# One copy of w2 in SBUF that is split where it lies, and a row scale from a sum on ScalarE

**Trace summary.** One profiled execution on the slowest core, in us unless ns is written; L12 is line 12 of the kernel. 1 busy time (PEld: TensorE's weight loads), 2 busy tenths in 40 slices (PEclk: granted clock), 3 DMA queues, 4 the chain that ended last, 5 costly groups with the idle time before them and its releaser, 6 DMA issues.

```text
span 558.0 us, 9301 instructions
## 1 busy us (share of the span) xinstructions
PE 474.6 (85%) x3140; PEld 297.5 (53%) x3140; DVE 424.8 (76%) x647; ACT 336.4 (60%) x624; POOL 183.6 (33%) x179
## 2 busy tenths in 40 slices
PE   2305535189999999999999999999999999999997
PEld 1202222137754776477647754775467546754863
DVE  2856568779989998988889889888979898834211
ACT  4878776658856676667666756675658575410110
POOL 5445251666751313131414141314141323020000
PEclk9965657559999999999999999999999999999999
DMA  7899799688967785777676847574949392921000
GB/s 241 215 195 219 183 252 189 140 189 209 172 143 151 158 144 129 154 140 142 126 157 122 161 118 165 122 160 115 150 78 184 94 153 76 168 73 37 20 1 38
DMA packets 220095, 79.27 MB, mean 142 GB/s; under 512 B 205584, under 2 KB 206224, under 8 KB 220048
## 3 DMA queue, kind: packets, MB, share of 16 engines
q1 hardware_dynamic: 220048, 78.68, 66.8%
HBM read 25.10 MB, written 4.26 MB: 53 GB/s over the span
## 4 chain that ended last, share of the span: by engine, by line
PE 61%; DVE 10%; DMA 8%; issue 6%; SPq 6%; ACT 5%; POOL 3%; DVEq 0%; POOLq 0%; ACTq 0%
PE psF L1126 8%; PE psF L1128 7%; PE psF L1127 7%; PE psF L1110 7%; PE psF L1111 6%; PE psF L1112 6%; PE psA L1057 4%; SPq L483 4%; PE ring L1040 3%; PE ring L1008 3%; DMA pt<-ph 3%; PE psM L1092 2%; DMA w1s<-w 2%; PE psF L1107 2%; PE psA L1067 2%
## 5 line engine op out<-in xcount | busy, mean ns | idle before, releaser
L1110 PE MATMUL psF<-x,w1s 128*128 128x256 f16 x448 | 122.3, 273 | 0.0
L1111 PE MATMUL psF<-x,w1s 128*128 128x256 f16 x448 | 122.1, 273 | 0.0
L1112 PE MATMUL psF<-x,w1s 128*128 128x256 f16 x448 | 122.1, 273 | 0.0
L688 ACT ACTIVATE pe<-ring,nmax 128x512 f32<-128x512 f32 x128 | 86.1, 679 | 17.2 <-DVE nmax L867 17.2
L1126 PE MATMUL psF<-w2h,hh 128*128 128x512 f16 x224 | 85.6, 382 | 0.9 <-DVE hl L973 0.9
L877 DVE SCALAR_TENSOR_TENSOR ph<-pe,ph 128x1024 f16<-128x1024 f32 x64 | 81.9, 1280 | 5.5 <-ACT ph L699 3.2
L867 DVE TENSOR_REDUCE nmax<-ring 128x2 f32<-128x1024 f32 x64 | 78.0, 1219 | 9.9 <-PE ring L1040 9.4
L1127 PE MATMUL psF<-w2h,hl 128*128 128x512 f16 x224 | 84.9, 379 | 0.0
L1128 PE MATMUL psF<-w2l,hh 128*128 128x512 f16 x224 | 84.9, 379 | 0.0
L699 ACT ACTIVATE ph<-pe 128x1024 f16<-128x1024 f32 x64 | 67.3, 1052 | 1.6 <-DMA pt<-ph 0.7
L747 ACT ACTIVATE hh<-psF 128x512 f16<-128x512 f32 x56 | 33.0, 590 | 57.7 <-PE psF L1112 57.5
(11 more groups left out here) (118 smaller groups left out, 860.3 us busy)
## 6 DMA issues: line engine op xcount, KB each, us to landing
stage<-in_w SPq DMA_DIRECT2D x42, 256.0 KB, 3.2
ct<-in_ctx SPq DMA_DIRECT2D x16, 256.0 KB, 3.0
xt<-in_x SPq DMA_DIRECT2D x16, 256.0 KB, 2.9
rows<-spare SPq DMA_DIRECT2D x32, 128.0 KB, 2.9
out<-res SPq DMA_DIRECT2D x16, 256.0 KB, 3.0
pt<-ph SPq DMA_TRANSPOSE x128, 3.2
hl<-in_c SPq DMA_DIRECT2D x1, 896.0 KB, 5.0
hh<-in_c SPq DMA_DIRECT2D x1, 256.0 KB, 5.7
```

Source lines behind the costliest of these rows:

```text
L688: act(pe[:, n % ESLOTS, k, :], bank(7 * p + 3 + i)[:, k, :], ACT.Exp, bias=nmax[:, n % 4, k:k + 1], accum_out=ssum[:, p % 4, col:col + 1]) ...
L1110: mm(o, w1s[:, 0, c, cols], xh, start=False, stop=False)
L1111: mm(o, w1s[:, 1, c, cols], xh, start=False, stop=False)
L1112: last = mm(o, w1s[:, 0, c, cols], xl, start=False, stop=(c == NC - 1))
```

**Timings so far.**

| What | Value |
|---|---|
| Median of 3 runs | 558.98 us (558.83 to 562.45) |
| The profiled execution | 560.13 us, its span 558.0 us |
| TensorE matmul busy | 474.6 us, 85% of the span |
| VectorE (DVE) busy | 424.8 us, 76% |
| ScalarE (ACT) busy | 336.4 us, 60% |
| GpSimd (POOL) busy | 183.6 us, 33% |
| DMA | 79.27 MB; the one hardware queue 66.8% of 16 engines' span |
| Mean granted TensorE clock | 0.926 of full speed |

**Computes.**

```python
# x, ctx: (32, 64, 512) f32; cross attention over 512 positions, then a feed-forward block
xn = layernorm(x)
q = einsum('oc,bcn->bon', Wq, xn) + bq          # 32 channels
k = einsum('oc,bcn->bon', Wk, ctx) + bk
v = einsum('oc,bcn->bon', Wv, ctx) + bv         # 64 channels
attention = softmax(einsum('bcn,bcm->bnm', q, k), axis=-1)
x = x + tanh(g_xattn) * (gamma * einsum('bcm,bnm->bcn', v, attention) + ctx)

xf = layernorm(x).reshape(2048, 512)
inter = xf @ c1_w.T @ c2_w.T                    # 1792 wide, in 56 blocks of 32
idx = argmax(inter.reshape(2048, 56, 32), -1) + 32 * arange(56)
h = relu(einsum('bkm,bm->bk', w1[idx], xf))     # one hidden unit of each block
out = einsum('bk,bkm->bm', h, w2t[idx])
x = x + tanh(g_ffn) * out
```

**Modification.** The w2 halves become one array `w2s` of 16 units, each of two f16 rows. Raw w2 unit u (f32, as large as both halves) is loaded once, into place u + 2, with no wait; the sum reads it there, and the split reads it there and writes place u. The high half of u therefore waits until unit u - 2, whose raw values lie in place u, is split. The staging buffer now serves w1 alone, with five slots. For the projected v, ACT sums absolute values (a new step `v_sum`) where DVE took the largest one, and the scale's constant is 32768 in the place of 8192. `c1_scale` states its wait for its input itself. All tables of beats (PAIR_*, TILE_*, WEIGHT_ITEMS) are replaced.

```diff
+VSC = 32768.0
-SLOTS = 6
+SLOTS = 5
+SPARE = 2
...
-        w2h, w2l = sb("w2h", [P, NU, N], F16), sb("w2l", [P, NU, N], F16)
+        w2s = sb("w2s", [P, NU + SPARE, 2, N], F16)
...
+        s_w2in = [sem(f"w2in{u}") for u in range(NU)]
...
+        def w2_raw(u):
+            return w2s[:, u + SPARE, :, :].rearrange("p h n -> p (h n)").bitcast(F32)
...
-            wloads = [(w1, u) for u in range(NU)] + [(w2, u) for u in range(NU)] * 2
             def load_weights(n):
-                if n < len(wloads):
-                    src, u = wloads[n]
+                u = n % NU
+                if n < NU:
                     if n >= SLOTS:
-                        wait_weights(eng, n - SLOTS)
-                    eng.dma_start(stage[:, n % SLOTS, :], src[u]).then_inc(s_w[n % SLOTS], 16)
+                        w1_split(eng, n - SLOTS)
+                    eng.dma_start(stage[:, n % SLOTS, :], w1[u]).then_inc(s_w[n % SLOTS], 16)
+                elif n < 2 * NU:
+                    eng.dma_start(w2_raw(u), w2[u]).then_inc(s_w2in[u], 16)
...
+            def v_sum(p):
+                eng.wait_ge(s_vps, p + 1)
+                wait(eng, s_att, p - 3)
+                wait(eng, s_vsum, p)
+                act(junk[:, 1, :], bank(7 * p + 2)[:, 0, :], ACT.Abs, saturate=False, accum_out=vsc[:, p % 4, 0:1]).then_inc(s_vsum, 1)
...
             def w2_sum(u):
-                n = NU + u
-                eng.wait_ge(s_w[n % SLOTS], 16 * (n // SLOTS + 1))
+                eng.wait_ge(s_w2in[u], 16)
                 eng.wait_ge(s_w1sum, NU)
                 wait(eng, s_w2mx, u)
-                act(junk[:, 0, :], stage[:, n % SLOTS, :], ACT.Abs, saturate=False, accum_out=w2max[:, u:u + 1]).then_inc(s_w2mx, 1)
+                act(junk[:, 0, :], w2_raw(u), ACT.Abs, saturate=False, accum_out=w2max[:, u:u + 1]).then_inc(s_w2mx, 1)
...
             def w2_high(u):
-                n = 2 * NU + u
-                eng.wait_ge(s_w[n % SLOTS], 16 * (n // SLOTS + 1))
+                eng.wait_ge(s_w2in[u], 16)
                 eng.wait_ge(s_gc, 7)
-                act(w2h[:, u, :], stage[:, n % SLOTS, :], ACT.Copy, scale=w2scale[:, u:u + 1]).then_inc(s_w2hi, 1)
+                if u >= SPARE:
+                    w2_split(eng, u - SPARE)
+                act(w2s[:, u, 0, :], w2_raw(u), ACT.Copy, scale=w2scale[:, u:u + 1]).then_inc(s_w2hi, 1)
...
             def v_scale(p):
-                eng.wait_ge(s_vps, p + 1)
+                eng.wait_ge(s_vsum, p + 1)
...
-                eng.tensor_reduce(v[:, 0:1], bank(7 * p + 2)[:, 0, :], AX_X, ALU.max, apply_absolute_value=True).then_inc(s_vsc, 1)
-                eng.wait_ge(s_vsc, 4 * p + 1)
-                eng.tensor_scalar(v[:, 1:2], v[:, 0:1], 1e-30, 1.0 / PSC, ALU.max, ALU.mult).then_inc(s_vsc, 1)
+                eng.tensor_scalar(v[:, 1:2], v[:, 0:1], 1e-30, 1.0 / VSC, ALU.max, ALU.mult).then_inc(s_vsc, 1)
...
-PAIR_AT = [0.09, 76.36, 141.33, 205.59, 270.19, 334.27, 397.69, 462.17, 525.17, 590.32, 654.26, 719.12, 782.29,
-        848.3, 911.67, 952.47]
+PAIR_AT = [15.07, 77.51, 122.8, 160.81, 197.75, 234.75, 271.48, 309.79, 347.39, 385.25, 422.75, 459.93, 496.93,
+        534.21, 571.03, 603.23]
...
-TILE_AT = [212.28, 325.18, 452.54, 581.58, 709.62, 838.57, 969.54, 1730.58]
+TILE_AT = [172.8, 251.77, 327.61, 403.22, 478.06, 551.21, 628.74, 1179.25]
```

More of the change, by code:

```diff
@@ L122 @@
-PAIR_TABLES = [PAIR_FIRST] + [PAIR_SECOND] + [PAIR_ITEMS] * 13 + [PAIR_LAST]
-PAIR_AT = [0.09, 76.36, 141.33, 205.59, 270.19, 334.27, 397.69, 462.17, 525.17, 590.32, 654.26, 719.12, 782.29,
-        848.3, 911.67, 952.47]
-TILE_FIRST = [(-22.23, "up", 0, 0), (-21.29, "up", 0, 1), (-20.81, "up", 1, 0), (-15.27, "up", 1, 1),
[8 rows of a table removed]
-              (45.35, "up", 13, 1), (46.86, "down", 0, 0), (49.77, "down", 0, 1), (54.18, "down", 0, 2),
-              (54.86, "relu", 6), (54.93, "down", 0, 3), (55.87, "down", 0, 4), (57.21, "down", 0, 5),
-              (57.68, "down", 0, 6), (58.44, "down", 0, 7), (58.6, "down", 0, 8), (60, "down", 0, 9),
-              (64.73, "down", 0, 10), (68.2, "down", 0, 11), (69.31, "h_low", 6), (69.39, "down", 0, 12),
-              (75.4, "down", 0, 13), (78.42, "down", 1, 0), (78.72, "down", 1, 1), (78.78, "down", 1, 2),
-              (81.16, "down", 1, 3), (83.72, "down", 1, 4), (89.46, "store", 0), (90.65, "down", 1, 5),
-              (91.55, "down", 1, 6), (92.13, "down", 1, 7), (97.26, "down", 1, 8), (99.19, "down", 1, 9),
-              (108.5, "down", 1, 10), (109.59, "send", 0), (110.94, "down", 1, 11), (117.72, "down", 1, 12),
-              (120.05, "down", 1, 13), (124.05, "store", 1), (138.69, "send", 1)]
@@ L165 @@
-TILE_LAST = [(-41.61, "up", 0, 0), (-32.32, "up", 0, 1), (-22.82, "up", 1, 0), (-22.78, "up", 1, 1),
[8 rows of a table removed]
-             (218.08, "h_low", 5), (229.65, "down", 0, 0), (236.03, "down", 0, 1), (237.07, "down", 0, 2),
-             (237.74, "down", 0, 3), (242.46, "up", 13, 1), (244.94, "relu", 6), (247.93, "down", 0, 4),
-             (251.47, "down", 0, 5), (253.55, "down", 0, 6), (261.21, "down", 0, 7), (283.71, "down", 0, 8),
-             (288.02, "down", 0, 9), (294.03, "down", 0, 10), (302.38, "h_low", 6), (308.39, "down", 0, 11),
-             (315.93, "down", 0, 12), (321.72, "down", 0, 13), (322.19, "store", 0), (324.93, "down", 1, 0),
-             (329.16, "down", 1, 1), (330.16, "down", 1, 2), (339.22, "down", 1, 3), (343.12, "down", 1, 4),
-             (360.67, "down", 1, 5), (364.18, "down", 1, 6), (369.42, "down", 1, 7), (369.78, "down", 1, 8),
-             (373.84, "down", 1, 9), (383.03, "down", 1, 10), (386.66, "down", 1, 11), (389.14, "down", 1, 12),
-             (391.08, "send", 0), (401.35, "down", 1, 13), (416.94, "store", 1), (424.78, "send", 1)]
@@ new lines @@
+PAIR_FIRST = [(-373.03, "power"), (-365.01, "ctx_high"), (-318.85, "stats"), (-258.8, "stats_sum"),
+              (-244.35, "load"), (-244.02, "ctx_low"), (-236.69, "xn"), (-230.23, "xn_high"), (-169.49, "xn_low"),
+              (-163.34, "proj_q"), (-147.38, "proj_k"), (-138.42, "q_high"), (-136.47, "q_low"),
+              (-121.8, "k_high"), (-110.47, "z_ctx"), (-82.97, "proj_v"), (-82.7, "k_low"), (-82.3, "v_sum"),
+              (-81.95, "z_add"), (-79.84, "energy", 0), (-76.72, "v_scale"), (-70.89, "v_high"),
+              (-64.08, "energy_max", 0), (-62.89, "energy_exp", 0), (-61.41, "v_low"), (-55.55, "p_high", 0),
+              (-42.63, "p_low", 0), (-38.09, "energy", 1), (-37.87, "turn_high", 0), (-36.14, "energy_max", 1),
+              (-33.46, "energy_exp", 1), (-29.11, "turn_v"), (-28.85, "p_high", 1), (-26.76, "energy", 2),
+              (-22.96, "energy", 3), (-22.24, "energy_max", 2), (-18.96, "p_low", 1), (-18.79, "energy_exp", 2),
+              (-5.65, "turn_high", 1), (-3.61, "energy_max", 3), (0.39, "turn_low", 0), (4.58, "energy_exp", 3),
+              (4.72, "p_high", 2), (16.73, "recip"), (17.05, "turn_low", 1), (27.48, "p_low", 2),
+              (43.35, "p_high", 3), (52.82, "recip_out"), (56.47, "p_low", 3), (57.32, "turn_high", 2),
+              (58.46, "turn_high", 3), (61.15, "turn_low", 2), (67.59, "turn_low", 3), (72.58, "recip_in"),
+              (75.05, "weigh_high"), (77.76, "weigh_low"), (80.7, "normed"), (80.85, "residual"),
+              (83.91, "res_stats"), (83.95, "res_sum"), (92.08, "res_power"), (92.73, "y_high"), (93.08, "y"),
+              (99.47, "y_low"), (103.37, "turn_x2"), (104.37, "rank"), (105.35, "rank_high"), (106.68, "rank_low"),
+              (106.91, "mask", 0), (107.66, "pick", 0), (112.47, "mask", 1), (115.1, "pick", 1),
+              (117.01, "mask", 2), (120.76, "pick", 2), (121.62, "mask", 3), (126.66, "pick", 3),
+              (134.99, "turn_mask")]
@@ new lines @@
+PAIR_SECOND = [(-92.38, "stats"), (-69.02, "stats_sum"), (-69.01, "power"), (-68.15, "ctx_high"),
+               (-65.75, "ctx_low"), (-65.7, "xn"), (-61.49, "xn_high"), (-58.98, "xn_low"), (-53.24, "proj_q"),
+               (-41.35, "z_ctx"), (-32.94, "q_high"), (-32.9, "proj_k"), (-29.65, "k_high"), (-19.29, "k_low"),
+               (-14.29, "q_low"), (-13.97, "proj_v"), (-13.86, "energy", 0), (-7.5, "energy_max", 0),
+               (-6.9, "v_sum"), (-5.28, "v_scale"), (-5.02, "energy_exp", 0), (-1.57, "v_high"), (0.56, "z_add"),
+               (0.61, "v_low"), (1.61, "p_high", 0), (2.07, "energy", 1), (2.2, "energy_max", 1),
+               (4.55, "energy_exp", 1), (7.4, "energy", 2), (9.34, "energy_max", 2), (10.26, "energy", 3),
+               (13.62, "p_low", 0), (15.33, "energy_max", 3), (15.38, "energy_exp", 2), (16.25, "p_high", 1),
+               (18.2, "turn_high", 0), (18.25, "turn_low", 0), (20.21, "p_low", 1), (20.37, "energy_exp", 3),
+               (26.93, "p_high", 2), (28.83, "load"), (28.88, "turn_high", 1), (29.11, "p_high", 3),
+               (30.2, "turn_low", 1), (30.23, "recip"), (33.05, "p_low", 2), (33.07, "turn_high", 2),
```

(115 more changed lines are left out.)

104 lines of the change are left out of this document (3 added, 101 removed), and 107 rows, old and new, of tables (TILE_FIRST, TILE_ITEMS, TILE_LAST, WEIGHT_ITEMS).

**Effect.** The kernel now needs 0.52% more time.

The changed kernel takes 562.57 us (median of 20 runs, 560.96 to 564.28), against 559.57 us before (median of 20 runs, 558.27 to 562.45). The ratio is 1.0052, 95% interval 1.0039 to 1.0065: slower by about 3 us, where 9 us less was forecast, so the forecast is off by 12 us. The execution profiled after took 560.96 us, its span 559.2 us; it is the fastest of the 20, so the two traces differ by less than the medians do.

The account below looks back on a forecast made before the run. The prediction took the opening as bound by a chain across DVE, ACT, POOL and one DMA queue, then TensorE as the limit. Less DMA traffic gave 558.98 - 9 = 550 us, v's scale nothing; range 538 to 562.

Parts of the forecast that it names:

- Two regimes: Whole kernel: TensorE limits from about 130 us on; before that, the chain through pairs 0 to 2 and the weights.
- the date of the first "up": End of the opening: only what brings the first wide-product matmul forward can move the kernel's end.
- The move of v's row scale from DVE to ACT: All 16 pairs: costs ACT 0.619 us and a 0.197 us read, spares DVE 0.689 us; given nothing.
- The guess that loads cost less queue time per byte than the average: Opening's DMA queue: loads probably cost less per byte than transposes, one reason to take 60% of 15.4 us.
- The term: Opening, first 130 us: 3.67 MB fewer loads save 15.4 us of DMA time, 60% counted: 9 us.
- The prediction's way to a slower kernel: Opening: delayed w2 splits or lagging DVE make first "up" or "down" 8 us later: 567 us; slower by over 1%: 0.13.

**Why the prediction was wrong.**

The kernel before takes 559.57 us and the changed one 562.57 us; 550 us was predicted, from 558.98 us less 9 us.

**What was right.** Two regimes: an opening until about 130 us in which TensorE is idle more than half of the time (busy 55.35 of 130 us before), and then a stretch in which it is the limit. Between 200 and 480 us TensorE is busy 279.98 of 280 us after the change, so mainly the date of the first "up" (the first matmul of the wide product, which ends the opening) moves the end. The move of v's row scale from DVE to ACT was given nothing, and neither order of steps shows a resolved effect: alone, in the old order, it gave a ratio of 1.0017 (0.9988 to 1.0045) to the kernel before, and with it taken out of the changed kernel 1.006 (1.0035 to 1.0085) was left beside 1.0052. (For v's own chain in the opening its rows add up to 0.619 + 0.197 - 0.689 = 0.13 us a pair, where it said about 0.2.) The guess that loads cost less queue time per byte than the average was right too: with 2.79 MB of loads less by 130 us the queue's share fell by 0.062 of 130 us, 8.1 us or 2.9 us a MB, where all bytes together cost 0.859 x 130 / 26.61 = 4.2 us a MB.

**The step that failed.** The prediction turned 3.67 MB less into 15.4 us of DMA time and counted 60% of it, 9 us, as time off the path. The term is zero, within what the runs resolve. With the second loads of w2 cut to an eighth, and every wait and order kept, the kernel took 560.48 us against 559.2 us (ratio 0.9989 to 1.0039, so a gain of 0.6 us at most), though the queue's share over the first 130 us fell from 85.9% to 79.7%; the changed kernel has 80.1%. With 14 loads of 256 KB put back into the changed kernel it took 562.67 us, as without them. A queue at 86% busy was not the limit, because hardly a step stood waiting for these loads: in the first 160 us of the kernel before, the one wait of a sum or split of w2 for the landing of its load is this (engine, line, what it waited for; total in us, times, longest):

```profile
ACT w2h L743 <- DMA stage<-in_w: 1.3, 1, 1.3
```

SyncE, which issues the transfers, waited 32.2 us in the first 130 us, 23.4 us of them for the split or the exponential that feeds a transpose of w1 or of the attention weights. The size of the saved traffic was also read a little high: by 130 us only 12 of the 14 loads had been issued (40 of 42), 3.15 MB and not 3.67 MB, and the changed kernel's queue moved 2.54 MB less. By 3.15 MB the term would have been about 8 us and not 9, which changes nothing in its failure.

**The step that was missing.** Raw w2 in SBUF has a price elsewhere: the staging buffer of w1 shrinks from six slots to five. The diff shows this and the prediction gave it no term. All DMAs are issued by SyncE in one order, so a load whose slot is not yet split holds up every transpose behind it. With five slots in place of six as the only change to the kernel before, it took 576.22 us against 560.2 us: 16 us. SyncE then stood at loads of w1 for 19.3 us between 12 and 52 us, against 0.9 us before; not all of that is added, as its waits of all kinds over the first 130 us grew from 32.2 to 45.0 us, and the first "up" came 16.4 us later. The Trainium skill, "DMA: Bandwidth & Descriptors", section "Anatomy of one DMA — SWDGE (gpsimd) path", says that a semaphore wait happens on the issuing sequencer ahead of the dispatch and not in the DMA engines. The section is on DMAs that GpSimd issues; here SyncE issues them, and this trace agrees: between 12 and 52 us the DMA engines are busy 0.69 of the time in the kernel with five slots, against 0.95 before, while SyncE stands at its loads.

**The main cause of the measured outcome.** The removed loads were worth nothing (560.48 us against 559.2 us with that traffic alone gone), and the lost staging slot costs 16 us in the old order, of which the new order wins back about 13. The whole change walked in the old order of steps took 575.49 us; in its own order it takes 562.57 us, and there SyncE stands at loads of w1 for 5.2 us between 12 and 52 us in place of 19.9. The prediction's way to a slower kernel was the new order, at 567 us. On this code the order is the remedy, and the wait that this way named, of a high half for the split two units earlier, does not appear in the changed kernel between 20 and 170 us. What the new order would do to the kernel before, with its six slots, was not tried.

**What stays open.** The last 3 us. They are neither the traffic nor the sum on ACT, by the runs above. They arise in the opening: three profiles of kernels with six slots in the old order (before; the loads cut short; the sum on ACT) date the first "up" at 126.6, 128.4 and 130.6 us, and three with five slots in the new order (changed; the loads put back; the maximum on DVE) at 131.2, 132.6 and 134.0 us, 4.1 us later in the mean. From there to the end the new order is 2.8 us shorter in the mean (428.6 against 431.4 us), for a reason that is not known. These are single executions, not the median ones, so the two do not add up to 3 us exactly.

The trace of the changed kernel shows a way for the opening. ACT sums all 14 units of w2 between 48.3 and 68.8 us, where before the sums were spread from 50.6 to 89.6 us. The attention output of pair 0 comes at 77.9 us where it came at 66.6 us. GpSimd's reduction over partitions, which needs all these sums, now stands ahead of the residual of pair 0 and of the layer norm of pair 2, for which ACT waits 4.12 us with steps of pair 1 behind it. The attention output of pair 1 then starts at 101.92 us where it started at 94.97 us. Its residual is only 2.8 us later (103.22 against 100.44 us), because before the change the same reduction stood in the way there. Its ranking, the last computation ahead of the first "up", ends 4.3 us later (126.43 against 122.15 us for the start of its last comparison), as DVE does more steps of pair 2 in between. That this is the rest is argued from the traces and was not tried, for example by moving the reduction in the list. With six slots in the new order pair 1 came no earlier (102.17 us), so the slot is an unlikely cause of the rest. That kernel had to give up one of w2's two spare units for the room and took 571.63 us, with 19.8 us of waits of ACT for splits, so its time says that the second spare is needed and not what the sixth slot is worth.

**What to carry to other kernels.**

A high busy share of the DMA queue does not by itself make bytes worth time. Ask which wait ends last at the transfers, and whether it is for the landing or for the data that feeds them; a cheap trial is to shrink a transfer and keep its waits. Where one engine issues every DMA in a fixed order, each wait in that list is a wait for all that stands behind it, so a buffer slot given away (16 us here) can outweigh the loads it saves (nothing resolved here), and a change of buffers has to be judged together with the order of the list.

**What the hardware showed that was not expected.**

A reduction over partitions on GpSimd is recorded with 0.38 us, but the engine does nothing else that the profile shows for 7 to 8 us behind it. The timeline of GpSimd in the kernel before (start, duration, line; in brackets the idle time before it):

```profile
90.65 0.38 POOL L605 PARTITION_ALL_REDUCE gmax<-gmax  x1 [5.45 <-DVE gmax L949]
99.09 1.27 POOL L553 TENSOR_TENSOR cs<-ct,cs 128x512 fp32r<-128x512 f32 x1 [8.06 <-issue]
```

After:

```profile
76.17 0.38 POOL L600 PARTITION_ALL_REDUCE gmax<-gmax  x1 [5.70 <-issue]
83.53 1.25 POOL L568 TENSOR_TENSOR res<-att,res 128x512 f32<-128x512 f32 x1 [6.98 <-issue]
```

In both, the next instruction starts 7 to 8 us behind the record's end, and the engine waited for nothing that the profile shows ("issue"). After the change the gap delays the residual of pair 0: its input, the attention output, ends at 79.05 us, and it starts at 83.53 us. The layer norm of pair 2 stands behind it, for which ACT waits, with steps of pair 1 behind that. Before the change the gap stood between the attention output of pair 1 (it ends at 96.11 us) and its residual (100.44 us). So a step recorded with 0.38 us can cost a chain some 4 us (before the change 1.27 us of them are another step of GpSimd), and where such a step stands in the list matters. Ahead of the call the two kernels differ: before, it starts 0.3 us behind the end of its input (90.20 + 0.17 us), after the change 5.3 us behind it (70.74 + 0.17 us). The Trainium skill, "GPSIMD Engine Reference", section "Instruction dispatch", tells of a load of code at the first call of a freshly loaded kernel, about 6 us with no visible instruction. The 5.70 us ahead of the call after the change are near that figure, the 8.06 and 6.98 us behind it are longer, and no run here tells whether any of them is this load.

TensorE's granted clock differed in the openings and the time did not follow it. Windows (TensorE busy first; then weight loads, DVE, ACT, POOL; the clock stands third from the end), before:

```profile
20.00:40.00 20.00, 5.82 (x15) 3.16 (x14) 15.69 (x27) 16.55 (x37) 9.84 (x9) 0.80 0.87 183
40.00:60.00 20.00, 10.00 (x35) 4.75 (x37) 10.95 (x19) 12.90 (x24) 10.26 (x8) 0.50 0.99 226
```

After:

```profile
20.00:40.00 20.00, 4.49 (x8) 2.16 (x8) 15.44 (x27) 15.48 (x37) 11.24 (x8) 1.00 0.88 179
40.00:60.00 20.00, 4.63 (x17) 2.76 (x18) 8.27 (x13) 18.51 (x43) 8.48 (x8) 1.00 1.06 282
```

Before, the granted clock is 0.80 on average between 20 and 40 us, where TensorE was busy 5.82 of 20 us, and 0.50 from 40 to 60 us, which is the lower of its two levels, 1.2 GHz. After the change TensorE was busy 4.49 and 4.63 us in these two stretches and kept 2.4 GHz. Of the two profiled executions the one with the higher mean clock (0.963 against 0.926) is the slower one (560.96 against 560.13 us), as in the opening TensorE mostly waits for the other engines. The opening still ends 4.6 us later there.
